# Attention on one Trainium2 core: VectorE's norm work over steps 3 to 11, denominators at step 4 and at the head of step 0

**Trace summary.** The page is one execution under the profiler, slowest core; times in us unless marked ns, Lnnn a source line. Parts: engine busy times, 40 slices in busy tenths (PEclk is TensorE's granted clock), DMA queues, the critical chain, the costliest instruction groups (busy, mean ns, idle before and its releaser), DMA issues.

```text
span 2091.6 us, 41713 instructions
## 1 busy us (share of the span) xinstructions
PE 1590.4 (76%) x13258; PEld 871.2 (42%) x13258; DVE 1464.3 (70%) x3590; ACT 1049.5 (50%) x1784; POOL 122.1 (6%) x100
## 2 busy tenths in 40 slices
PE   2435533889899898989899898989844599999950
PEld 2223422434344343434344343434323376666640
DVE  5577565576666757576766767576677588888887
ACT  1323333555555555555555555555523366666643
POOL 5100000000000000000000000000000211112013
PEclk8767765999999999999999999999965599999985
DMA  5000000000000000000000000000000000000001
GB/s 151 12 1 0 1 1 1 1 0 0 0 0 0 0 0 0 0 0 0 0 0 0 0 0 0 0 0 0 0 0 0 21 11 10 10 10 10 0 0 40
DMA packets 19690, 14.70 MB, mean 7 GB/s; under 512 B 2488, under 2 KB 17216, under 8 KB 19520
## 3 DMA queue, kind: packets, MB, share of 16 engines
q1 hardware_dynamic: 19648, 14.24, 2.3%
HBM read 12.14 MB, written 2.10 MB: 7 GB/s over the span
## 4 chain that ended last, share of the span: by engine, by line
PE 58%; DVE 24%; issue 9%; ACT 5%; DVEq 1%; SPq 1%; ACTq 0%; POOL 0%; POOLq 0%; DMA 0%; PEldq 0%
PE av L564 11%; PE sc L534 10%; DVE ve L749 4%; PE wk L541 3%; PE sc L525 3%; PE av L1141 3%; PE av L1143 2%; PE av L1145 2%; PE sc L1129 2%; PE sc L1131 2%; PE sc L1130 2%; DVE qkn L756 2%; DVE bst L308 2%; PE wk L471 2%; PE wk L449 2%
## 5 line engine op out<-in xcount | busy, mean ns | idle before, releaser
L564 PE MATMUL av<-probs,v_rows 128*64 128x512 f32 (+3 forms) x1536 | 340.4, 522 | 10.3 <-ACT probs L697 10.3
L697 ACT ACTIVATE probs<-sc 128x1024 f32<-128x1024 f32 (+3 forms) x384 | 305.1, 803 | 52.0 <-PE sc L534 52.0
L826 DVE TENSOR_TENSOR psums<-psums,probs 128x1024 f32<-128x1024 f32 (+3 forms) x256 | 218.9, 855 | 117.1 <-ACT probs L697 115.0
L534 PE MATMUL sc<-opq,opk 64*128 64x512 f16 (+3 forms) x2310 | 259.6, 331 | 0.0
L1173 ACT ACTIVATE probs<-sc,mb 128x512 f32<-128x512 f32 x256 | 165.5, 680 | 118.6 <-PE sc L1131 105.4
L806 DVE TENSOR_TENSOR psums<-wk,psums 128x512 f32<-128x512 f32 x65 | 44.6, 686 | 180.9 <-ACT psums L661 180.9
L534 PEld LDWEIGHTS sc<-opq,opk 64*128 64x128 f16 x2310 | 79.3, 95 | 126.9 <-issue 74.9
L564 PEld LDWEIGHTS av<-probs,v_rows 128*64 128x64 f32 x1536 | 83.2, 137 | 110.2 <-issue 83.6
L534 PE MATMUL sc<-ramp_s,opb 64*128 64x512 f16 (+3 forms) x770 | 126.4, 325 | 0.0
L618 ACT ACTIVATE raw<-wk 128x512 f32<-128x512 f32 x136 | 81.2, 598 | 84.5 <-PE wk L451 82.7
L350 ACT ACTIVATE v_rows<-x,fac 128x128 f32 (+1 forms) x128 | 50.9, 480 | 143.2 <-DVE fac L344 143.2
(11 more groups left out here) (272 smaller groups left out, 3821.2 us busy)
## 6 DMA issues: line engine op xcount, KB each, us to landing
stage<-in_L_ffn_W SPq DMA_DIRECT2D x18, 256.0 KB, 2.6
x<-in_L_attn_embeddings SPq DMA_DIRECT2D x4, 512.0 KB, 6.9
out<-x SPq DMA_DIRECT2D x4, 512.0 KB, 3.2
ramp_s<-const_ramp SPq DMA_DIRECT2D x1, 1152.0 KB
wk<-in_L_attn_Wk SPq DMA_DIRECT2D x1, 512.0 KB
uw<-in_L_attn_u SPq DMA_DIRECT2D x1, 512.0 KB
wp<-in_L_attn_Wproj SPq DMA_DIRECT2D x1, 512.0 KB
stage<-in_L_attn_Wq SPq DMA_DIRECT2D x2, 256.0 KB, 3.4
```

Of the source, the lines that this page charges most:

```text
L534: last = pe.matmul(sc[s % 2][:, e * 512:e * 512 + w], left[half, :], right[half, :], start=n_part == 0 and not diagonal, stop=n_part == 3, ...
L564: last = pe.matmul(av[c][e * D:(e + 1) * D, off:HALF], v_rows[u][:, kt, e * D:(e + 1) * D], probs[s % NPROBS][:, e, 0:HALF - off], start=k ...
L697: act.activation(probs[s % NPROBS][:, :, 0:w], sc[s % 2][:, :].rearrange("p (e q) -> p e q", e=2)[:, :, 0:w], ACT.Exp).then_inc(at_exp.sem, 1)
L826: dve.tensor_tensor(total[:, :, off:HALF], base[:, :, off:HALF], p[:, :, 0:HALF - off], ALU.add).then_inc(at_sum.sem, 1)
```

**Old kernel.**

| what | value |
|---|---|
| measured time, median | 2091.29 us |
| time of the profiled execution | 2093.41 us |
| its span in the profile | 2091.6 us |
| busy: PE, DVE, ACT | 1590.4, 1464.3, 1049.5 us |
| in the loop, from 355 to 1480 us (1125 us): PE, DVE, ACT busy | 1001.15, 762.03, 611.83 us |
| granted TensorE clock there | 0.97 |
| start of one second-half normalisation (L809) and of the next pair's | 883.53 and 919.94 us |
| DVE L749 (reduction of the squares) and L756 (q and k normed), each once a pair | 2.28 us each |
| PE, first matmul of L449 in step 0, start of the last L451 of the two projections there | 915.40 and 916.61 us |

**Reference program.**

```python
q = _rmsnorm((x @ Wq).reshape(B, T, H, D), q_rms_w)
k = _rmsnorm((x @ Wk).reshape(B, T, H, D), k_rms_w)
v = (x @ Wv).reshape(B, T, H, D)
gate = softplus(einsum('bthd,hd->bht', k, u_n) / sqrt(D))
bias = -dist * (softplus(omega) * slopes) * gate      # one slope per head, gate per key
bias = where(causal, bias, -inf)
attn = softmax(einsum('bihd,bjhd->bhij', q, k) * D**-0.5 + bias)
y = einsum('bhij,bjhd->bihd', attn, v).reshape(B, T, H * D)
return y @ Wproj
```

**Patch.** The order of the fills changes: the second half's denominators move from the end to the head of step 0, the first half's from the end of step 6 to the end of step 4. The 15 uses of the banks now alternate throughout. ScalarE's squares move from step 2 to 3, its softplus from step 8 to 10. VectorE's reduction of the squares moves from step 4 to 3, the mean and inverse root from 4 to 5, the norm and the gate from 5 to 8, the bias rows from 9 to 11.

```diff
-        FILL = {0: [(QK, 0), (QK, 1), (DEN, 1)], 1: [(QK, 2)], 2: [(QK, 3)], 3: [(PR, 0)], 4: [(PR, 1)], 5: [(T, 0)],
-                6: [(T, 1), (DEN, 0)], 7: [(T, 2)], 8: [(T, 3)], 9: [(TBIAS, 0), (V, 0)], 10: [(V, 1)], 11: []}
+        FILL = {0: [(DEN, 1), (QK, 0), (QK, 1)], 1: [(QK, 2)], 2: [(QK, 3)], 3: [(PR, 0)], 4: [(PR, 1), (DEN, 0)],
+                5: [(T, 0)], 6: [(T, 1)], 7: [(T, 2)], 8: [(T, 3)], 9: [(TBIAS, 0), (V, 0)], 10: [(V, 1)], 11: []}
...
-        BANK_OF = [n % 2 for n in range(USES - 2)] + [0, 1]
+        BANK_OF = [n % 2 for n in range(USES)]
...
-                        if s == 2:
+                        if s == 3:
                             squares(turn, n + 2, u, (ORDER[QK, 2], ORDER[QK, 3]))
-                        if s == 8:
+                        if s == 10:
                             softplus(n + 2)
...
-            def rows_first(a, st, u):
+            def rows_reduce(a, st, u):

                 dve.wait_ge(at_sq.sem, at_sq.at(a, 1))
                 dve.tensor_reduce(ve[:, :], qkn[u][:, :, :, :].rearrange("p t h d -> p (t h) d"), AX, ALU.add).then_inc(st.sem, st.one())
+
+            def rows_root(a, st, u):
                 dve.wait_ge(st.sem, st.now())
...
-                        if s == 4:
-                            rows_first(a, st, u)
+                        if s == 3:
+                            rows_reduce(a, st, u)
                         if s == 5:
+                            rows_root(a, st, u)
+                        if s == 8:
                             rows_norm(a, st, u)
                             rows_gate(a, st, b_next, p_next)
-                        if s == 9:
+                        if s == 11:
                             rows_bias(a, st, u, p_next)
```

More of the change, by code:

```diff
@@ L846, in attention_dve @@
                     st = Steps(at_d, a)
-                    rows_first(a, st, a)
+                    rows_reduce(a, st, a)
+                    rows_root(a, st, a)
                     rows_norm(a, st, a)
```

**Effect.** Faster: a run takes 3.4% less time than it did.

The changed kernel takes 2019.41 us (median of four runs, 2018.66 to 2029.0), against 2090.6 us for the kernel before in the same comparison: ratio 0.9658, 95% interval 0.9638 to 0.9677. That is 71 us less, in the forecast range of 2008 to 2074 and better than its middle.

What follows compares the result with a forecast made beforehand. TensorE sets the head-pair loop's time, waiting mostly on two shared wk banks. Gains 3.3 + 0.3 less costs 1.5 and 0.4 give 1.7 us a pair, times 32 pairs 54 us: 2037 us, range 2008 to 2074.

Steps and rivals of the forecast that it cites:

- The direction and the mechanism: Head-pair loop: TensorE waits for wk banks VectorE hands back late; faster by over 0.5%, chance 0.90.
- the move of the first half's denominators: Step 4: these denominators meet a free bank, ending a 57.6 us TensorE wait on VectorE's opk subtraction; no separate size.
- the denominators at the head of step 0: Head of step 0: they take bank 0, the second q/k projection wants it back; TensorE idles about 1.5 us a pair.
- the wait of the denominators at step 6: First half's denominators, behind both key transposes: their wait for VectorE's opk subtraction, 57.6 us in total, goes.
- that of the transpose behind them: Transpose behind the first half's denominators: its wait, 22.3 us in total, goes.
- the squares: ScalarE's squares, moved behind the exp of step 3: should free another 0.3 us a pair.
- V's first use: Its 21.3 us bank wait goes; a wait for the last query subtraction, behind VectorE's backlog, comes: 0.4 us a pair.
- The strongest counter-case: ScalarE's exp (steps 1, 5) held, VectorE's backlog reaching last transposes: 2 us a pair, about 2101 us; slower 0.04.

**Why the prediction was right, and where it was not.**

**The direction and the mechanism.** I forecast 2037 us, range 2008 to 2074; the kernel took 2019.41 us. The reason given was that TensorE waits for a `wk` bank which VectorE hands back late, because long norm operations stand ahead of a short subtraction in its queue. That is the main cause. In the traces the reduction, the root and a sum stood right ahead of the first key subtraction before the change, and TensorE waited for it 57.6 us in total; after the change neither key subtraction holds a matmul. With VectorE's and ScalarE's norm work spread over steps 3 to 11 and the denominators left where they were, the kernel took 1968.78 us against 2092.87 before it, 0.9399 of it; all of the gain, and more, lies there. In that kernel no matmul waits for a key subtraction any more, and a pair of heads takes 32.32 us instead of 36.16.

The Trainium skill says the same of the queues: in "TensorE: Matmul & The Clock Gate", section "Architectural detail: the array is 16× 32×32, not 1× 128×128", VectorE and ScalarE are called strictly first in, first out. The traces agree: with only the reduction moved, the second key subtraction started at 916.86 us, behind the 2.29 us norm that had started at 913.11.

**The step that failed: crediting the move of the first half's denominators.** The prediction said that these "meet a bank that is free" at step 4, and named the shorter queue of step 5 beside it as if both earned the gain. The move earns nothing. With both denominators moved but the norm work left in place, the kernel took 2190.16 us, 97 us slower than before, 3.09 us a pair. Half of that (1.54 us) is the second half's denominators at the head of step 0. In the other half the first half's denominators stopped waiting, but their normalisation (a wait of 1.50 us for ScalarE in the timeline, then three operations of about 0.69 us) came ahead of the reduction and the root on VectorE, and the late subtractions held the transposes: the stretches from step 6, 7 and 8 to the next took 5.32, 4.36 and 4.15 us, instead of 4.04, 2.57 and 3.67. With the spread made and these denominators put back at step 6, the kernel took 2015.88 us against 2019.41 for the whole change (0.9604 to 0.964 and 0.9638 to 0.9677 of the kernel before), and a pair 33.68 us against 34.01.

**The term that was right: the denominators at the head of step 0.** I counted an idle of 1.5 us in each pair, since the bank comes back only when ScalarE's logarithm and exponential and VectorE's product are over. The trace has a wait of 1.41 us, and the stretch from step 11 to the next pair's step 0 is 1.55 us longer. Putting these denominators alone back behind the two projections gave 1973.41 us: the move costs 46 us of what the spread had won.

**The sizes.** Per pair, predicted and then measured by step lengths (from TensorE's product of probabilities and values in one step to the same in the next): the wait of the denominators at step 6, 1.9 and 2.15 us; that of the transpose behind them, 0.7 and 1.26 us; the squares, 0.3 and 0.39 us; V's first use, a gain of 0.3 (0.7 less 0.4) and a loss of 0.09; the head of step 0, a loss of 1.5 and 1.55. Together 1.7 and 2.15 us. Two terms were mis-sized. One is the transpose's wait. Its 22.3 us are 17 waits of 1.3 us, and I divided them by 31 pairs; but the stretch from step 6 to 7, in which this wait falls, was long in every pair, 4.08 us in most and 3.56 at least, against 2.78 after the change. Of the 30 pairs between the first and the last, 13 have no such wait. In these 13, and in no other of the 30, the granted clock fell to the 1.2 GHz level in or just ahead of that stretch, and TensorE spent on slower matmuls the time that it else would have waited. The other is V's first use (the first values fill, at step 9). It only swapped the engine that it waits for: 0.69 us a pair for ScalarE's copy of the bias became 0.77 us for VectorE's last query subtraction (23.0 us in 30 instances), for which I had put 0.4.

**The sum.** 31 distances between pairs at 36.16 - 34.01 = 2.15 us are 67 us of the 74.8 us between the two profiled spans, and the last pair 3.9 us more. Of the remaining 4.2 us, 3.5 lie ahead of the loop's first product, where the code is the same. What sets them isn't shown; kernels with the same code ahead of the loop reached its first product between 371.7 and 378.8 us.

**The strongest counter-case** was that a VectorE backlog would reach the last transposes, for 2101 us. In the whole change it reached only V's first use, and no product waited for an exponential on ScalarE, which was the other part of that case. But it is real: it is what the fills alone ran into.

**The two halves of the spread are not independent.** Moving only squares, reduction and root took 2055.26 us, moving only norm, gate and bias rows 2060.2 us: 38 and 33 us off 2092.98, 71 together, while both at once gave 124 us. One reason is that the first alone moves its wait on: the step with the denominators lost its 2.0 us, but the next one rose from 4.08 to 5.02 us in most pairs, as the norm still stood ahead of the second subtraction. The other is TensorE's clock: each half alone leaves a long wait in every pair, and by the step lengths the stretches of low clock behind it cost 0.5 us a pair in either kernel, against 0.1 before and none with both halves (below). Of the 1.8 us a pair by which the two gains together fall short of the joint one, each reason accounts for about half.

**What to carry to other kernels.**

Where a few PSUM banks are shared in turn, look for the short operation that gives a bank back, and count what stands ahead of it in its engine's queue: here moving 2 us operations by one to three steps, with no work saved and VectorE only about 70% busy before, was worth 124 us of 2093. Move all of the long operations past the short ones, since moving one may only move the wait to the next bank. And don't reorder the bank's users so that one whose result goes through two other engines stands only one short piece ahead of the next user of its bank: that cost 46 us here.

**What the runs showed of the hardware that I had not expected.**

A short wait of TensorE can cost more than its length. Behind waits of about 1.9 us on the bank, in some pairs, the granted clock was at the 1.2 GHz level for a stretch: in the kernel with only the norm moved, 0.51 from 779 to 781 us, where the product of probabilities and values took 1.87 us instead of 1.03 and the scores 1.46 instead of 0.82. Such a pair was about 1.6 us longer where no later wait absorbed it (4.32 us from step 6 to 7 instead of 2.73). Over the loop the mean pair of that kernel was 35.21 us, while one put together from the usual length of each step is 34.7: the clock took 0.5 us a pair, about 16 us in all. The kernel before had lost about 3 us in this way; the difference of 13 us covers the 10 us by which the kernel missed its expectation. With only the reduction moved, where the wait of 2.2 us stands one step later, it is 0.5 us a pair too. The kernel before shows a granted clock of 0.98 from 375 to 1496 us, the changed one 1.00 from 370 to 1410 us, and the one with only the spread 1.00 too. Why the clock fell in some of these pairs and not in the others isn't shown.

In the kernel before, the second wait swallowed most of the cost: 36.16 us in the mean, 36.06 by the usual steps. Its timeline in one such pair, behind a wait of 1.93 us on the bank:

```profile
682.36 1.93 PE L564 MATMUL av<-probs,v_rows 128*64 128x512 f32 x4
...
685.85 0.66 PE L471 MATMUL wk<-ident_s,qkn 128*128 128x128 f32 x4
```

The granted clock is 0.50 from 683 to 685 us. From step 6 to 7 it is 4.08 us, as in the pairs at full clock, but the transpose (L471) has no wait of 1.31 us ahead of it: the slower matmuls filled that time. So a view of waits shows too little where the clock is low, and when one wait is taken away, the cost of the low clock comes into the open.

The Trainium skill, in "TensorE: Matmul & The Clock Gate", section "What's actually happening", says that a gate passes only a part of the clock's pulses, by how busy TensorE has been lately. The traces agree as far as they go: the loops in which every pair has a wait of 1.9 us or more on a bank have the low stretches, and the others, the whole change with its waits of 1.4 us among them, have none from 390 us to the end of the loop.
